# First stage of an adaLN attention kernel: loads, projection steps and shift/scale groups in another order

**Trace summary.** How to read it: one execution, slowest core, us unless ns; L and a number is a source line. 1 busy time by engine, 2 the same in 40 slices (tenths; PEclk the granted TensorE clock), 3 DMA queues, 4 the chain that set the end, 5 groups by cost and what they waited for, 6 DMA issues and landing times. The chain is left out here.

```text
span 551.1 us, 7404 instructions; the slowest of 8 cores (546.5 to 551.1 us)
## 1 busy us (share of the span) xinstructions
PE 498.5 (90%) x2680; PEld 419.5 (76%) x2680; DVE 405.0 (73%) x724; ACT 272.8 (50%) x507; POOL 106.5 (19%) x60
## 2 busy tenths in 40 slices
PE   0578797999999999999998899999998999999995
PEld 0465675888877887888786788888876877898995
DVE  4999636865984887697498759668698795996754
ACT  1556564564754564557374355645528636431320
POOL 1034552101201111020121103011005920001110
PEclk9979897999999999999999999999999999999999
DMA  7996035422252150242332616310764041000011
GB/s 206 333 334 233 1 78 152 150 80 78 88 142 77 54 175 1 77 152 78 116 109 62 182 69 198 110 53 24 249 209 180 33 174 38 1 1 39 1 59 55
DMA packets 16291, 61.33 MB, mean 111 GB/s; under 512 B 2304, under 2 KB 2688, under 8 KB 15232
## 3 DMA queue, kind: packets, MB, share of 16 engines
q1 hardware_dynamic: 16256, 60.87, 34.4%
HBM read 54.57 MB, written 2.10 MB: 103 GB/s over the span
## 5 line engine op out<-in xcount | busy, mean ns | idle before, releaser
L615 PE MATMUL psX<-hT_hi,W_hi 128*128 128x512 f32 x280 | 115.0, 411 | 0.0
L615 PE MATMUL psX<-hT_hi,W_lo 128*128 128x512 f32 x280 | 110.6, 395 | 0.0
L615 PE MATMUL psX<-hT_lo,W_hi 128*128 128x512 f32 x280 | 110.6, 395 | 0.0
L517 POOL TENSOR_TENSOR W_lo<-W_in,W_hi 128x1024 fp32r<-128x1024 f32 x21 | 50.8, 2422 | 254.9 <-ACT W_hi L904 254.9
L830 ACT ACTIVATE PT_hi<-psT 128x512 fp32r<-128x512 f32 (+1 forms) x96 | 47.1, 526 | 58.1 <-PE psT L583 57.6
L615 PEld LDWEIGHTS psX<-hT_hi,W_lo 128*128 128x128 f32 x280 | 53.0, 189 | 11.5
L1019 DVE TENSOR_SCALAR Pb<-Pb,rinv 128x256 f32<-128x256 f32 (+1 forms) x64 | 61.0, 953 | 0.3
L615 PEld LDWEIGHTS psX<-hT_lo,W_hi 128*128 128x128 f32 x280 | 53.4, 191 | 9.1
L615 PEld LDWEIGHTS psX<-hT_hi,W_hi 128*128 128x128 f32 x280 | 53.4, 191 | 8.9
L1027 DVE TENSOR_TENSOR PT_lo<-psT,PT_hi 128x512 fp32r<-128x512 f32 (+1 forms) x96 | 54.2, 591 | 3.3 <-ACT PT_hi L830 3.2
L583 PE MATMUL psT<-identf,Pb 128*128 128x128 f32 x320 | 47.7, 278 | 8.2 <-DVE PT_lo L1027 4.2
(11 more groups left out here) (266 smaller groups left out, 1016.8 us busy)
## 6 DMA issues: line engine op xcount, KB each, us to landing
late_w<-in_wlate SPq DMA_DIRECT2D x32, 512.0 KB, 4.8
W_in<-in_wqkv SPq DMA_DIRECT2D x23, 512.0 KB, 5.2
early_w<-in_wearly SPq DMA_DIRECT2D x16, 512.0 KB, 18.1
Ww_in<-in_w SPq DMA_DIRECT2D x4, 1160.0 KB, 8.6
xn<-in_x SPq DMA_DIRECT2D x8, 512.0 KB, 14.7
Qx<-Qs SPq DMA_DIRECT2D x16, 256.0 KB, 3.6
Wo_in<-in_wo SPq DMA_DIRECT2D x4, 1024.0 KB, 11.4
xt<-in_x SPq DMA_DIRECT2D x4, 512.0 KB, 5.1
```

Source lines behind the costliest of these rows:

```text
L517: pool.tensor_tensor(out=W[1][:, part, :, :], in0=W_in[:, n % 2, :, :], in1=W[0][:, part, :, :].bitcast(F32), op=ALU.subtract).then_inc(w_ ...
L615: last = pe.matmul(out, weight, moving, start=i == 0, stop=i == ZMM - 1)
```

**Timings so far.**

- median of 3 runs: 552.78 us (551.95 to 553.13)
- the profiled execution: 553.0 us
- its span, slowest core: 551.1 us (cores 546.5 to 551.1)
- TensorE busy: 498.5 us, 90%
- VectorE busy: 405.0 us, 73%
- ScalarE busy: 272.8 us, 50%
- GpSimd busy: 106.5 us, 19%
- early_w<-in_wearly, 16 loads: 512.0 KB each
- xn<-in_x, 8 loads: 512.0 KB each

**Computes.**

```python
x = L0_attn_x                                   # (4, 1024, 1024), float32
mod = (_silu(L0_c) @ L0_wmod).reshape(4, 6, 1, -1)
sa, ca, ga, sb, cb, gb = (mod[:, i] for i in range(6))
ga, gb = (sign(g) * max(abs(g), 0.25) for g in (ga, gb))
h = _layernorm(x) * (1 + ca) + sa               # shift sa and scale 1 + ca, one value per feature
x = x + ga * causal_attention(h, Wq, Wk, Wv, Wo, bo)    # 16 heads of 64
h = _layernorm(x) * (1 + cb) + sb
x = x + gb * (h @ W.T + b + top2_lora(h))
```

**Modification.** The feature tiles are taken in five groups (2, 2, 2, 1, 1) instead of three (4, 2, 2), and the 16 steps, transposes and columns follow these. The first group's vectors no longer go through VectorE: TensorE multiplies each piece of its weights by the column of silu(c) and accumulates in PSUM. The running sums of the other groups are held in PSUM, and only their last step writes to SBUF. The first tile of x is issued ahead of c; the other half of x is issued behind four weight pieces, ahead of the K and V weights, where it stood behind eight pieces and the K and V weights. The Q unit's first two steps stand ahead of the last two own transposes. VectorE takes two of the eight own copies out of PSUM, GpSimd the low parts of K's and V's weights. The mask is made later. There are 3 and 10 dummy matmuls at two places instead of 8 at one.

```diff
-MOD_GROUPS = ((0, 1, 2, 3), (4, 5), (6, 7))
-GROUP_PIECES = (range(0, 8), range(8, 12), range(12, 16))
-COLUMNS_BEHIND = {6: 1, 10: 2}
-TRANSPOSES_BEHIND = {3: (0, 1), 4: (2,), 5: (3,), 6: (4,), 7: (5,), 10: (6,), 11: (7,)}
+MOD_GROUPS = ((0, 1), (2, 3), (4, 5), (6,), (7,))
+GROUP_PIECES = (range(0, 4), range(4, 8), range(8, 12), range(12, 14), range(14, 16))
+COLUMNS_BEHIND = {3: 1, 6: 2, 9: 3, 11: 4}
+TRANSPOSES_BEHIND = {1: (0, 1), 3: (2, 3), 7: (4, 5), 11: (6, 7)}
+RAW_ACT, RAW_DVE = (0, 2, 4, 5, 6, 7), (1, 3)
+WARM_UPS = (3, 10)
...
+        early_running = psS[0][:, 0:HALF]
...
+            load_x(range(1))
             sp.dma_start(c_in[:, :], c).then_inc(c_loaded, 16)
...
+            load_x(range(1, OWN))
             load_w(0, 0)
             for i in GROUP_PIECES[0]:
                 load_early(i)
+            sp.dma_start(limit[:, :], other_limit).then_inc(limit_loaded, 16)
+            load_x(range(OWN, TT))
             load_w(0, 1)
             sp.dma_start(first_v_in, wqkv[0, 2, :, :, :]).then_inc(first_v_loaded, 16)
-            load_x(OTHER_HALF)
...
             for i in range(len(FIRST_STEPS) - 1):
+                if i == 2:
+                    first_w_lo(1, W_in[:, 1, :, :])
+                    first_w_lo(2, first_v_in)
...
+            def early_piece_columns(i):
+                group, rows = piece_rows(i)
+                blocks = 2 * len(MOD_GROUPS[group])
+                pe.wait_ge(early_loaded[i % EARLY_RING], 16)
+                for r, k in enumerate(rows):
+                    for b in range(blocks):
+                        block = early_w[i % EARLY_RING][:, (r * blocks + b) * P:(r * blocks + b + 1) * P]
+                        last = pe.matmul(psPV[:, b:b + 1], block, c_silu[:, k:k + 1], start=k == 0 and b == 0,
+                                         stop=k == KT - 1, skip_group_check=True)
+                last.then_inc(early_pe, 1)
...
             pe.wait_ge(consts_ready, 3)
-            for k in range(KT):
+            pe.wait_ge(silu_ready, 1)
+            for i in GROUP_PIECES[0][:3]:
+                early_piece_columns(i)
+            for k in range(4):
                 own_transposes(k)
-            pe.wait_ge(early_sum, KT - 3)
+            early_piece_columns(GROUP_PIECES[0][3])
+            own_transposes(4)
+            own_transposes(5)
             pe.wait_ge(whi_done, 1)
-            warm_up(WARM_UP)
-            early_columns(0)
+            warm_up(WARM_UPS[0])
+            for i in range(2):
+                first_projection(i, HIS_FIRST, (QUNIT,))
+            for i in range(2):
+                first_projection(i, LO_SECOND, (QUNIT,))
+            own_transposes(6)
+            own_transposes(7)
+            warm_up(WARM_UPS[1])
             for i in range(len(FIRST_STEPS)):
-                first_projection(i, HIS_FIRST)
+                rest = HALF_UNITS[OWN_HALF][1:] if i < 2 else None
+                first_projection(i, HIS_FIRST, rest)
...
-            for k in range(KT):
-                act.wait_ge(lnt_done, k + 1)
-                act.activation(raw_half(k), psT[k % 2][:, :], ACT.Copy).then_inc(raw_done, 1)
-            act.wait_ge(w_in[1], 16)
-            first_w_hi(1, W_in[:, 1, :, :])
-            act.wait_ge(first_v_loaded, 16)
-            first_w_hi(2, first_v_in)
+            raw_copy(RAW_ACT[0])
+            raw_copy(RAW_ACT[1])
             for i, (half, k) in enumerate(FIRST_STEPS):
...
-                if i == 4:
+                if i == 2:
+                    for late in RAW_ACT[2:]:
+                        raw_copy(late)
+                    act.wait_ge(w_in[1], 16)
+                    first_w_hi(1, W_in[:, 1, :, :])
+                    act.wait_ge(first_v_loaded, 16)
+                    first_w_hi(2, first_v_in)
                     normalize_rows(OTHER_HALF)
...
                     if k == 0:
-                        ins = dve.tensor_scalar(a, w, c_silu[:, k:k + 1], None, ALU.mult)
+                        ins = dve.tensor_scalar(running, w, c_silu[:, k:k + 1], None, ALU.mult)
                     else:
-                        ins = dve.scalar_tensor_tensor(out=a, in0=w, scalar=c_silu[:, k:k + 1], in1=a, op0=ALU.mult,
-                                                       op1=ALU.add)
+                        ins = dve.scalar_tensor_tensor(out=early_acc[group] if k == KT - 1 else running, in0=w,
+                                                       scalar=c_silu[:, k:k + 1], in1=running, op0=ALU.mult, op1=ALU.add)
...
             norm_rows(OWN_HALF)
-            for i in GROUP_PIECES[0]:
-                early_piece(i)
             first_w_lo(0, W_in[:, 0, :, :])
-            first_w_lo(1, W_in[:, 1, :, :])
-            first_w_lo(2, first_v_in)
+            for k in RAW_DVE:
+                raw_copy(k)
+            make_mask()
             norm_rows(OTHER_HALF)
-            for group in (1, 2):
-                for i in GROUP_PIECES[group]:
+            for pieces in GROUP_PIECES[1:]:
+                for i in pieces:
                     early_piece(i)
```

More of the change, by code:

```diff
@@ L113 @@
 NORM_ACT = 2
-WARM_UP = 8
 OWN_HALF, OTHER_HALF = range(2)
@@ L282, in attention_phase @@
         late_w = sb("late_w", [P, 2, E])
-        early_acc = (acc[:, :], late_w[:, 0, 0:HALF], late_w[:, 0, HALF:E])
+        early_acc = (None, acc[:, 0:HALF], acc[:, HALF:E], late_w[:, 0, 0:2 * P], late_w[:, 0, HALF:HALF + 2 * P])
         first_v_in = late_w[:, 1, :].rearrange("p (k q) -> p k q", q=P)
@@ L316, in attention_phase @@
             sem("early_sum"), sem("early_cols"), sem("mod_ready"), sem("first_v_loaded"))
-        raw_done = sem("raw_done")
+        raw_act, raw_dve, early_pe = sem("raw_act"), sem("raw_dve"), sem("early_pe")
         lnt_done, lnaff_done, lnhi_done, lnlo_done = (
@@ L381, in step_of, with piece_group, piece_rows, wait_raw @@
             return FIRST_STEPS.index((half, k))
+        def piece_group(i):
+            return next(g for g, pieces in enumerate(GROUP_PIECES) if i in pieces)
+        def piece_rows(i):
+            group = piece_group(i)
+            rows = KT // len(GROUP_PIECES[group])
+            first = (i - GROUP_PIECES[group][0]) * rows
+            return group, range(first, first + rows)
+        def wait_raw(eng, k):
+            if k in RAW_DVE:
+                eng.wait_ge(raw_dve, RAW_DVE.index(k) + 1)
+            else:
+                eng.wait_ge(raw_act, RAW_ACT.index(k) + 1)
         def raw_half(k):
@@ L402, in load_early @@
                 if i >= EARLY_RING:
-                    sp.wait_ge(early_sum, i - EARLY_RING + 1)
+                    group, rows = piece_rows(i - EARLY_RING)
+                    if group:
+                        sp.wait_ge(early_sum, KT * (group - 1) + rows[-1] + 1)
+                    else:
+                        sp.wait_ge(early_pe, i - EARLY_RING + 1)
                 sp.dma_start(early_w[i % EARLY_RING][:, :], wearly[i, :, :]).then_inc(early_loaded[i % EARLY_RING], 16)
@@ L422, in swap_q, with load_x @@
                 sp.dma_start(Qx[par][D:P, :, :].bitcast(F32), Qs[par][0:D, :, :].bitcast(F32)).then_inc(qx_done, 16)
+            def load_x(tiles):
+                for t in tiles:
+                    sp.dma_start(xn[:, t, :], x[t * P:(t + 1) * P, :]).then_inc(x_loaded[t], 16)
+            load_x(range(1))
             sp.dma_start(c_in[:, :], c).then_inc(c_loaded, 16)
[L425 to L431, removed]
+            load_x(range(1, OWN))
             load_w(0, 0)
@@ L518, in split_w, with first_w_lo @@
                                    in1=W[0][:, part, :, :].bitcast(F32), op=ALU.subtract).then_inc(w_ready, 1)
+            def first_w_lo(part, source):
+                pool.wait_ge(whi_done, part + 1)
+                pool.wait_ge(w_ready, part)
+                pool.tensor_tensor(out=W[1][:, part, :, :], in0=source, in1=W[0][:, part, :, :].bitcast(F32),
+                                   op=ALU.subtract).then_inc(w_ready, 1)
             for i in range(len(FIRST_STEPS) - 1):
+                if i == 2:
+                    first_w_lo(1, W_in[:, 1, :, :])
+                    first_w_lo(2, first_v_in)
                 pool.wait_ge(lnhi_done, i + 1)
@@ L649, in early_columns @@
             def early_columns(group):
-                pe.wait_ge(early_sum, KT * (group + 1))
-                if group:
-                    pe.wait_ge(mod_ready, 2 * group)
+                pe.wait_ge(early_sum, KT * group)
+                pe.wait_ge(mod_ready, 2 * group)
                 for i in range(2 * len(MOD_GROUPS[group])):
@@ L671, in own_transposes @@
                 if k >= 2:
-                    pe.wait_ge(raw_done, k - 1)
+                    wait_raw(pe, k - 2)
                 transpose_tile(OWN_HALF, k)
@@ L677, in other_transposes @@
                 if k < 2:
-                    pe.wait_ge(raw_done, KT)
+                    wait_raw(pe, KT - 2 + k)
                 else:
@@ L681, in other_transposes, with first_projection @@
                 transpose_tile(OTHER_HALF, k)
```

(96 more changed lines are left out.)

**Forecast.** The prediction took TensorE's waits for shift and scale vectors to bound the first stage: 67.5 us at full clock plus 1 to 2.5 ends it near 69 instead of 74.9; 6 us off 552.8 gives 546.7 us, range 543.0 to 550.5.

**Effect.** New time over old: 1.012, so slower.

The changed kernel takes 558.71 us (median of 4 runs, 558.37 to 558.92), the kernel before 552.37 us in the same comparison. The ratio is 1.012, with a 95% interval of 1.0105 to 1.0134: 1.2% slower.

What follows compares the result with a forecast made beforehand.

Steps and rivals of the forecast that it cites:

- The first stage sets the end, and what follows moves with it: First stage, until the fifth unit's projection: ends near 69 us instead of 74.9; TensorE-bound rest moves along, 6 us off 552.8.
- The columns cost 4 to 6 us, largely in idle time: First group on TensorE: 32 column products at about 0.12 to 0.23 us each, some 4 to 6 us, largely while idle.
- The marks that follow: First stage: first projection step near 26 to 27 us, full steps 36, second group's columns 44, its projection 46.5, end 69.
- Low parts of K and V on GpSimd hold the full steps: First stage, slower way: twice VectorE's time holds full steps until 40, clock drops, stage ends 2 us later; slower 0.09.
- Sums freed of GpSimd: VectorE's sums in the first stage: slowed beside GpSimd, a 512-wide step taking 1.33 us; the 1024-wide sums leave VectorE.
- The lower clock adds 1 to 2.5 us: First stage on TensorE: half-clock stretches, as at 35 to 40 us, and short waits for GpSimd's low parts together add 1 to 2.5.

**Why the prediction was wrong.**

The main cause of the slower kernel: TensorE was given the first shift/scale group, 32 column products that cost it 13.8 us on the slowest core (12.2 to 13.8 on the eight) in front of and among the own transposes. The second, of like size: the low parts of K's and V's weights went to GpSimd, which took 2.4 to 2.6 us for each and slowed VectorE beside it. The changed kernel's ratio to the kernel before was 1.012 and, in a second comparison, 1.0096. With the first group's sums put back on VectorE alone it was 1.0048, with both put back 0.9992. With the low parts put back alone it was 1.0042, on a chip on which the changed kernel was not run; on that chip's four cores at the higher clock it was 1.006.

The prediction was 546.7 us, a gain of 6; 558.7 was measured. Step by step:

- **The first stage sets the end, and what follows moves with it.** Right in the main. The fifth unit's projection, which ends the stage, starts 5.3 us later on the slowest core (80.18 for 74.89 us) and 4.9 on the mean of the eight cores, and the time rose by 6.3. From 100 to 200 us TensorE is busy 98.62 us in both traces. About 1 us of the 6.3 is not explained by the stage.
- **The columns cost 4 to 6 us, largely in idle time.** This step failed, in its number and its place. It took 32 matmul rows for 32 products; a float32 product is two rows, which the trace of before showed already, 16 rows for a group of four feature tiles with two vectors each. Its two row times, 0.12 and 0.23 us, give 3.8 to 7.4 us for 32 rows, not 4 to 6, and 7.7 to 14.7 us for the 64 that came; 13.8 was measured, at 0.215 a row. And only the time up to 19.4 us, when the transposes could start, was idle: 3.7 us from 15.67. The other 10 of the 13.8 us pushed back transposes, copies, normalization and weights alike. With 28 of the 32 products left out and nothing else touched, the kernel took 0.9918 of the time before, and the stage ended 9.6 us earlier on the mean of the cores than in the changed kernel. That is the size of the missing term, with the work left out; done on VectorE instead, the same sums let the stage end 2.4 us earlier.
- **The marks that follow.** With that one term taken out most were near. The forecast had the first projection matmul at 26 to 27 us, full steps, with the K and V weights, near 36, the second group's columns near 44, its first projection near 46.5 and the stage's end near 69. With few columns left the trace has 25.36, 36.08, 45.81, 48.68, and 72.19 on that core (69.5 on the mean). The changed kernel has 35.84, 45.86, 55.30, 58.16 and 80.18: the same chain, 8 to 10 us later. The other groups' running sums, forecast to start near 35, started at 38.9 even with few columns, behind the low parts, and at 46.3 in the changed kernel.
- **Low parts of K and V on GpSimd hold the full steps (those that use the K and V weights too), the forecast's way to the slower side (555 us).** The mechanism was there, as an unlikely way and without what GpSimd does to VectorE. GpSimd took 2.36 and 2.61 us where VectorE took 1.22 each. VectorE's normalization took 5.59 us beside it (3.5 to 5.6 by core) and 1.53 without, so the running sums started later too. With the first group's sums already back on VectorE, putting the low parts back as well took the ratio from 1.0048 to 0.9992 and the mean stage end from 76.0 to 72.4 us. TensorE's idle stretch ahead of V's weights was followed by matmuls 0.43 us apart at a granted clock of 0.50; with the low parts back on VectorE they started 0.22 to 0.34 apart on three of eight cores, and with both parts back on seven. The Trainium skill, SBUF — State Buffer, section Who interferes with whom, says that a VectorE `tensor_scalar` in its two-port mode and a GpSimd instruction take one shared port pair whole, and that the later one waits. The trace agrees: the normalization ended 0.55 us behind GpSimd's second low part.
- **Sums freed of GpSimd.** Right in direction. A 512-wide step took 0.82 us in PSUM for 1.33 in SBUF beside GpSimd, and six 256-wide steps in PSUM took 3.19 us with GpSimd at work and 3.18 with it idle. It is no longer what TensorE waits for: the last two groups' sums were done at 63.7 and 68.0 us, ahead of their columns at 71.5 and 74.3.
- **The lower clock adds 1 to 2.5 us.** It reached into the columns as well, where the forecast had not looked for it. With dummy matmuls ahead of them the first 48 rows took 7.90 us for 10.37 on the profile's slowest core, and the kernel 1.0058 of the time before. The clock fell back among the columns all the same.

What stays open: how much of the group's price on TensorE is the clock and how much the count of rows. With dummy matmuls ahead, one core ran 32 of the rows at the upper clock in 3.66 us; all 64 would take an estimated 7.3 us at that rate (twice 3.66), against 13.8. A kernel with all columns at the upper clock was not run. Nor is the share of the low parts alone sure, as said above.

**What to carry to other kernels.**

Before giving work to an engine that is idle, count its instructions in the trace, not in the source, take the row time from a stretch at the clock that it will meet (0.114 or 0.215 us a row here), and ask what in that engine's order stands behind it: idle time is free only until the next thing in the queue is ready. A matmul with one moving column pays for a whole weight load (the first 48 rows had 48 loads, busy 10.31 us beside 10.37 of matmuls). Here VectorE made the same sums in eight steps of 0.75 to 0.80 us, and it had time for them: in the changed kernel it did nothing from 20 to 25 us. With that the ratio fell from 1.0096 to 1.0048. Work handed to GpSimd is paid twice where it holds up an operation of VectorE beside it: here two low parts took 2.36 and 2.61 us for 1.22 each, and the normalization 5.59 for 1.53.

**What the runs showed of the hardware.**

- With dummy matmuls ahead, TensorE's granted clock fell from 1.00 to 0.50 while the engine was busy 2.00 of 2.00 us with nothing but rows of 128x128 weights and one moving column. In the changed kernel, without the dummy matmuls, the first 48 of these rows took 10.37 us, the lower rate, from the first to the last on all eight cores. The Trainium skill, TensorE: Matmul & The Clock Gate, section What's actually happening, calls the lower clock the default and says that activity releases it; in the run with dummy matmuls ahead the trace agrees at the start (17 rows in 1.87 us), and it shows besides that the clock fell while the columns ran without a gap.
- The clock column can mislead early in a trace. In the changed kernel it shows 1.00 from 15 to 35 us, but projection matmuls at 35.84 last 0.63 us and start 0.43 apart, as they do from 45 to 50 where it shows 0.50. So the stretch was read as 1.2 GHz from the durations. The same page, section Seeing it yourself, says that the clock events of a trace have been seen to be unreliable. Here it is the stretch ahead of the first event that misleads: the first clock event of that core, to 1.00, is at 37.2 us, where the spacing of the matmuls falls from 0.43 to 0.27.
- A float32 column product is two matmul rows, each with its own weight load, at about 0.12 us a row where the granted clock is 1.00 and matmuls run at their upper rate (8 rows in 0.95 us) and 0.213 at half clock (16 rows in 3.41 us).
